# Moving layer norms, routing and scatters of an attention and mixture-of-experts kernel from its lead-in into its main slots

## The diff under test

Layer norms 2 to 7 move to slots 0, 1, 3, 4, 6 and 7; the routing to slots 9 to 17, with 13 of its steps on GpSimd; the scatters to slots 17 on, three a slot. Shared tiles 0 to 3 stand in the lead-in, 4 to 12 in slots 1 to 32, the last three in slots 114, 117 and 120; the routed tiles take two of every three slots from 42 to 99. HBM rows are zeroed by 13 small transfers in slots 2 to 14 in place of three large ones before the slots, and the last 11 slots' exponentials use four banks.

```diff
-    SH0 = -LEAD
-    RT0 = SH0 + 2 * SH_TILES
-    GATHER0 = RT0 + 2 * RT_TILES + 2
-    COMBINE0 = SLOTS - 16
-    ROUTE0 = -7
-    SCAT0 = -1
-    EARLY = BATCH // 2
+    SH_EARLY = 13
+    SH_AT = [-10, -8, -6, -4, 1, 4, 8, 12, 16, 20, 24, 28, 32, 114, 117, 120]
+    RT_AT = [42 + 3 * r // 2 for r in range(RT_TILES)]
+    TILE_AT = SH_AT[:SH_EARLY] + RT_AT + SH_AT[SH_EARLY:]
+    GATHER0 = RT_AT[-1] + 3
+    COMBINE_AT = [GATHER0 + 6 + 3 * b for b in range(BATCH - 1)]
+    LN_AT = [None, None, 0, 1, 3, 4, 6, 7]
+    PREFIX_AT = 13
+    SCAT0 = 17
+    FILL0, FILLS, FILL_ROWS = 2, 13, 6
+    RING4 = 4 * (SLOTS - LEAD + 1)
...
+        def st_bank(n):
+            return ST[n % 2] if n < RING4 or n % 4 < 2 else S[n % 2]
...
-        R_IDX1, R_IDX2, R_EXP, R_STEPS = 38, 39, 42, 42
+        R_HOT, R_IDX, R_STEPS = 14, 38, 41
+        R_DVE = {n: 36 + n if n < 14 else 50 + n - 14 for n in range(19)} | {
+            24: 58, 25: 59, 34: 64, 35: 65, 36: 66, 37: 67, 38: 68, 39: 69, 40: 70}
+        R_POOL = {n: 13 if n < 24 else 14 for n in (19, 20, 21, 22, 23, 26, 27, 28, 29, 30, 31, 32, 33)}
...
                 if slot >= SCAT0:
-                    for i in range(4):
+                    for _ in range(3):
                         if scat < TOPK * NT:
-                            gp.wait_ge(s_mx, 4 * (slot + LEAD) + 1 + i)
                             scatter(scat)
...
-            for b in range(1, EARLY):
-                normalise(b)
-                copy_xT(b)
+            copy_xT(1)
+            gate_exp(0, 2, O)
...
                     if k == 1:
...
-                        x = EARLY + slot + LEAD
-                        if x < BATCH:
+                        x = norm_at(slot)
+                        if x is not None:
                             normalise(x)
...
-                    if slot >= ROUTE0:
-                        for _ in range(2):
-                            if step < R_STEPS:
-                                route(step)
-                                step += 1
+                    for n in range(R_STEPS):
+                        if R_DVE.get(n) == 4 * slot + k:
+                            route(n)
...
-                        pe.wait_ge(s_rt, R_POS)
-                if n >= 2:
+                if n >= RING4 + 4:
+                    pe.wait_ge(s_p, n - 3)
+                elif n >= RING4 + 2:
+                    pe.wait_ge(s_mx, 4 * SLOTS)
+                elif n >= 2:
                     pe.wait_ge(s_p, n - 1)
...
-                mm(ST[n % 2][:, :], kop[b % 2][at:at + BAND, c, t * P:(t + 1) * P], qop[b % 2][at:at + BAND, c, :],
+                mm(st_bank(n)[:, :], kop[b % 2][at:at + BAND, c, t * P:(t + 1) * P], qop[b % 2][at:at + BAND, c, :],
                    start=True, stop=True, tile_position=(at, 0)).then_inc(s_st, 1)
```

More of the change, by code:

```diff
@@ L68, in differential_attention_moe_block, with routed, shared, norm_at @@
     ys = nc.dram_tensor("ys", (ROWS, D), f32, kind="Internal").ap()
-    def tile_slot(j):
-        return SH0 + 2 * j if j < SH_TILES else RT0 + 2 * (j - SH_TILES)
     def tile_at(slot):
[L74 to L78, removed]
+        return TILE_AT.index(slot) if slot in TILE_AT else None
+    def routed(j):
+        return j - SH_EARLY if j is not None and SH_EARLY <= j < SH_EARLY + RT_TILES else None
+    def shared(j):
+        if j is None or routed(j) is not None:
+            return None
+        return j if j < SH_EARLY else j - RT_TILES
+    def norm_at(slot):
+        return LN_AT.index(slot) if slot in LN_AT else None
     ctx = ExitStack()
@@ L105, in differential_attention_moe_block @@
         wsh = sb("wsh", [P, 3 * FF])
-        wrt = [sb(f"wrt{i}", [P, 3 * FF]) for i in range(NW)]
+        wrt_all = sb("wrt_all", [P, NW * 3 * FF])
+        wrt = [wrt_all[:, i * 3 * FF:(i + 1) * 3 * FF] for i in range(NW)]
         base = sb("base", [P, NT, D])
@@ L141, in differential_attention_moe_block, with scratch @@
         ysb = [sb(f"ysb{i}", [P, 2, D]) for i in range(2)]
-        eg, gate = [nT[:, i * NT * E:(i + 1) * NT * E].rearrange("p (i e) -> p i e", e=E) for i in range(2)]
-        hot1, hot2 = [oT[1][:, i * NT * E:(i + 1) * NT * E].rearrange("p (i e) -> p i e", e=E) for i in range(2)]
+        def scratch(at, blocks):
+            return wrt_all[:, at * NT * E:(at + blocks) * NT * E].rearrange("p (i e) -> p i e", e=E)
+        eg, gate, hot1, hot2 = [scratch(i, 1) for i in range(4)]
+        scan = [scratch(6, 2), scratch(4, 2)]
+        pre = scratch(8, 1)
         cand = sb("cand", [P, NT, E])
         hot = sb("hot", [P, NT, E])
-        scan = [o_n[i][:, :, :].rearrange("p t (i e) -> p (t i) e", e=E) for i in range(2)]
         rank = sb("rank", [P, E])
@@ L256, in _ @@
             sp.dma_start(woT[:, :], wo).then_inc(s_small, 16)
+            sp.dma_start(wsh[:, :], wexp[E]).then_inc(s_wsh, 16)
             load_x(2)
-            load_x(3)
-            sp.dma_start(wsh[:, :], wexp[E]).then_inc(s_wsh, 16)
-            load_x(4)
             sp.wait_ge(s_pads, 2)
             lay_half(0, 0)
-            load_x(5)
             lay_half(0, 1)
-            load_x(6)
-            load_x(7)
+            for b in range(3, BATCH):
+                load_x(b)
             sp.wait_ge(s_ones, 1)
@@ L274, in _ @@
             sp.wait_ge(s_pz, 1)
[L275 to L278, removed]
             for slot in range(-LEAD, SLOTS + POST):
@@ L293, in _, with over @@
                     lay_m(2 * (b + 1))
[L294 to L301, removed]
+                if FILL0 <= slot < FILL0 + FILLS:
+                    sp.dma_start(xs.rearrange("(p n r) d -> n p r d", p=P, n=FILLS)[slot - FILL0],
+                                 xst[0][:, 0:1, :].to_broadcast([P, FILL_ROWS, D])).then_inc(s_fill, 16)
+                r = routed(tile_at(slot + 3))
+                if r is not None:
+                    load_tile(r)
+                r = routed(tile_at(slot - 2))
+                if r is not None:
+                    store_y(r)
+                if slot - 1 in COMBINE_AT:
+                    store_out(COMBINE_AT.index(slot - 1))
             store_out(BATCH - 1)
             sp.wait_ge(s_out, 16 * BATCH)
+        def over(col, width):
+            return col.unsqueeze(2).to_broadcast([col.shape[0], col.shape[1], width])
         @block.gpsimd
@@ L369, in gather, with route @@
                     gp.wait_ge(s_v, BATCH)
+                if b == BATCH - 1 and t == 0 and k == 0:
+                    gp.wait_ge(s_h3, TILES)
                 G.indirect_dma_start(gbuf[b][:, k, t, :], None, ys[:, :],
                                      bass.IndirectOffsetOnAxis(ap=slot_i[:, k, QT * b + t:QT * b + t + 1], axis=0)).then_inc(s_g[b], 16)
+            def route(n):
+                gp.wait_ge(s_rt, n)
+                if n == 19:
+                    gp.wait_ge(s_pc, 1)
+                if 19 <= n < 24:
+                    a, c, d = scan[(n - 19) % 2], scan[(n - 18) % 2], 1 << (n - 19)
+                    G.tensor_tensor(c[:, NT:2 * NT, :], a[:, NT:2 * NT, :], a[:, NT - d:2 * NT - d, :], ALU.add).then_inc(s_rt, 1)
+                if 26 <= n < 29:
+                    a, c, d = ecnt[(n - 26) % 2], ecnt[(n - 25) % 2], 1 << (n - 26)
+                    G.tensor_tensor(c[:, E:2 * E], a[:, E:2 * E], a[:, E - d:2 * E - d], ALU.add).then_inc(s_rt, 1)
+                if n == 29:
+                    G.tensor_scalar(ebase[:, :], ecnt[1][:, E - 1:2 * E - 1], float(TOK), None, ALU.mult).then_inc(s_rt, 1)
+                if n == 30:
+                    G.tensor_tensor(cand[:, :, :], scan[1][:, NT - 1:2 * NT - 1, :],
+                                    ebase[:, :].unsqueeze(1).to_broadcast([P, NT, E]), ALU.add).then_inc(s_rt, 1)
+                if n == 31:
+                    G.tensor_tensor(cand[:, :, :], pre[:, :, :], cand[:, :, :], ALU.add).then_inc(s_rt, 1)
+                if n == 32:
+                    G.tensor_tensor(hot1[:, :, :], hot1[:, :, :], cand[:, :, :], ALU.mult).then_inc(s_rt, 1)
+                if n == 33:
+                    G.tensor_tensor(hot2[:, :, :], hot2[:, :, :], cand[:, :, :], ALU.mult).then_inc(s_rt, 1)
             G.memset(qop[0][:, :, :].bitcast(f32), 0.0).then_inc(s_pads, 1)
@@ L402, in _ @@
                 G.memset(ecnt[i][:, 0:E], 0.0).then_inc(s_rset, 1)
-            for b in range(1, BATCH):
-                add_bias(b)
+            gp.wait_ge(s_rset, 6)
             scat, gath = 0, 0
@@ L408, in _ @@
                 b, s = slot // QUADS, slot % QUADS
+                x = norm_at(slot)
+                if x is not None:
+                    ln_pow(x)
+                x = norm_at(slot - 1)
+                if x is not None:
+                    add_bias(x)
                 if s == 2 and 1 <= b:
@@ L414, in _ @@
                     unpack(b, (s - 6) // 4)
+                for n in range(R_STEPS):
+                    if R_POOL.get(n) == slot:
+                        route(n)
                 if slot >= SCAT0:
-                    for i in range(4):
```

(157 more changed lines are left out.)

73 lines of the change are left out of this document (22 added, 51 removed).

## The computation

```python
def attn(x, Wq, Wk, Wv, norm_w, Wo, bo, diff_weight):   # x: 8 x 512 x 128, 8 heads, two maps each, F = 8
    qs = (x @ Wq.T).reshape(b, s, H, 2, F); ks = (x @ Wk.T).reshape(b, s, H, 2, F)
    vs = (x @ Wv.T).reshape(b, s, H, DH)
    atts = softmax(einsum('bqhif,bkhif->ibhqk', qs, ks) * F ** -0.5, axis=-1)
    o = einsum('bhqk,bkhe->bqhe', atts[0] - diff_weight * atts[1], vs)
    rms = rsqrt(mean(o * o, axis=(-2, -1), keepdims=True) + eps)
    return ((o * rms * norm_w).reshape(b, s, e) @ Wo.T + bo) * (1.0 - diff_weight)

def ffn(x, Wg, Ws1, Ws3, Ws2, We1, We3, We2):           # 8 routed experts, top 2, one shared
    gates = sigmoid(x @ Wg)
    vals, idx = top_k(gates, 2); vals = vals / vals.sum(-1, keepdims=True)
    w = zeros((T, E)).at[arange(T)[:, None], idx].add(vals)
    shared = silu(x @ Ws1) * (x @ Ws3) @ Ws2
    h = silu(einsum('td,edf->tef', x, We1)) * einsum('td,edf->tef', x, We3)
    return (shared + einsum('tef,efd,te->td', h, We2, w)) / 3

xn = layernorm(x)
out = x + attn(xn, ...) + ffn(xn, ...)
```

## Where the time went without the edit

| | before |
|---|---|
| time, median of three runs (lowest to highest) | 785.25 us (783.96 to 790.8) |
| profiled execution: time, span | 785.06 us, 783.3 us |
| busy: TensorE, VectorE, ScalarE, GpSimd | 85%, 63%, 52%, 27% |

### One profiled run, no edit

The page is one execution under the profiler, slowest core; times in us unless marked ns, Lnnn a source line. Parts: engine busy times, 40 slices in busy tenths (PEclk is TensorE's granted clock), DMA queues, the critical chain, the costliest instruction groups (busy, mean ns, idle before and its releaser), DMA issues.

```text
span 783.3 us, 11104 instructions
## 1 busy us (share of the span) xinstructions
PE 667.4 (85%) x3570; PEld 350.9 (45%) x3570; DVE 493.0 (63%) x1039; ACT 410.9 (52%) x799; POOL 212.9 (27%) x274
## 2 busy tenths in 40 slices
PE   6666778879899999999999999999999867658685
PEld 5544445435455555555545554555455323223122
DVE  5565976556487677766776776768677545446222
ACT  3321003445466666667666766666667444435453
POOL 4652006667620001000100010001000464546501
PEclk8575757989899999999999999999999788777658
DMA  4443002122140414232413342333232011112200
GB/s 147 112 185 131 0 4 93 44 70 71 40 139 20 145 46 144 70 122 81 124 63 122 94 124 67 123 92 102 77 114 69 28 36 30 31 44 68 62 27 15
DMA packets 41714, 62.15 MB, mean 79 GB/s; under 512 B 7032, under 2 KB 25592, under 8 KB 41272
## 3 DMA queue, kind: packets, MB, share of 16 engines
q1 hardware_dynamic: 37560, 53.04, 21.5%
q0 software_dynamic: 4096, 8.40, 3.7%
HBM read 27.46 MB, written 16.52 MB: 56 GB/s over the span
## 4 chain that ended last, share of the span: by engine, by line
PE 67%; DVE 16%; issue 10%; ACT 3%; another core or an unknown queue 2%; POOL 1%; DMA 1%; SPq 0%; DVEq 0%; ACTq 0%
PE ST L959 15%; PE F L1004 13%; PE O L973 13%; PE F L1015 8%; PE S L945 6%; DVE rowmax L696 6%; DVE ub L718 3%; DVE hid L727 3%; PE F L918 1%; PE F L882 1%; ACT probs L518 1%; ACT xn L434 1%; PE F L887 1%; PE F L934 1%
## 5 line engine op out<-in xcount | busy, mean ns | idle before, releaser
L696 DVE TENSOR_REDUCE rowmax<-S 128x1 f32<-128x512 f32 x512 | 339.7, 682 | 215.7 <-PE S L945 172.9
L518 ACT ACTIVATE probs<-ST 128x512 f32<-128x512 f32 x512 | 279.2, 594 | 109.9 <-PE ST L959 90.3
L959 PE MATMUL ST<-qop,kop 64*128 64x512 f32 x512 | 204.2, 482 | 44.6 <-issue 29.2
L945 PE MATMUL S<-kop,qop 62*128 62x512 f32 x512 | 211.1, 495 | 16.4 <-DVE rowmax L696 14.2
L959 PEld LDWEIGHTS ST<-qop,kop 64*128 64x128 f32 x512 | 82.2, 196 | 156.8 <-issue 96.6
L973 PE MATMUL O<-probs,vop 128*32 128x512 f32 x1024 | 150.4, 657 | 0.0
L336 POOL TENSOR_SCALAR o_inv<-o_inv,ndw 128x8 f32<-128x8 f32 x32 | 10.3, 322 | 404.5 <-DVE o_inv L742 404.4
L945 PEld LDWEIGHTS S<-kop,qop 62*128 62x128 f32 x512 | 84.7, 196 | 39.8 <-DVE rowmax L696 32.9
L358 POOL DMA_INDIRECT xs<-xn,slot_i x64 | 61.9, 967 | 86.2 <-DVE rowmax L696 72.2
L1004 PE MATMUL F<-xsT,wrt 128*128 128x256 f32 x312 | 77.8, 392 | 0.0
L1004 PEld LDWEIGHTS F<-xsT,wrt 128*128 128x128 f32 x312 | 56.1, 189 | 18.7 <-issue 12.6
(11 more groups left out here) (131 smaller groups left out, 564.4 us busy)
## 6 DMA issues: line engine op xcount, KB each, us to landing
wrt<-in_wexp SPq DMA_DIRECT2D x39, 384.0 KB, 3.1
qop<-qparts SPq DMA_DIRECT2D x64, 128.0 KB
kop<-kparts SPq DMA_DIRECT2D x64, 128.0 KB
xs<-probs SPq DMA_DIRECT2D x3, 1664.0 KB, 9.0
xst<-xs SPq DMA_DIRECT2D x39, 128.0 KB, 3.0
ys<-ysb SPq DMA_DIRECT2D x39, 128.0 KB, 1.7
base<-in_x SPq DMA_DIRECT2D x8, 256.0 KB, 3.4
out_x<-base SPq DMA_DIRECT2D x8, 256.0 KB
```

The source lines that it names most:

```text
L518: A(probs[:, n % NP, :], ST[n % 2][:, :], ACT.Exp, scale=SCALE).then_inc(s_p, 1)
L696: V.reduce_max(rowmax[hf][:, 1 - k % 2, q // 2 % HC, (2 * q + k // 2) % QT:(2 * q + k // 2) % QT + 1], S[n % 2][:, :], AX).then_inc(s_mx, 1)
L945: mm(S[n % 2][:, :], qop[b % 2][at:at + TERMS, c, t * P:(t + 1) * P], kop[b % 2][at:at + TERMS, c, :], start=True, stop=True, tile_positio ...
L959: mm(ST[n % 2][:, :], kop[b % 2][at:at + BAND, c, t * P:(t + 1) * P], qop[b % 2][at:at + BAND, c, :], start=True, stop=True, tile_position ...
```

## Timing with the edit

The edit cost 4.2% of the run time.

The changed kernel took 824.77 us (median of ten runs, 812.08 to 830.45), the kernel before 786.75 us beside it (780.78 to 792.13): a ratio of 1.0425, 95% interval 1.0357 to 1.0494. It is slower by some 4%.

What follows compares the result with a forecast made beforehand. The prediction split the time into a lead-in, a stretch limited by TensorE, and a tail without feed-forward tiles. Lead-in 85, slots 0 to 41 196, slots 42 to 99 304 and tail 170 gave 755, stated as 750 us, range 728 to 772.

Steps and rivals of the forecast that it cites:

- The lead-in: Twelve slots before slot 0, holding row maxima and four tiles after the change: 56 us, slot 0 beginning near 85, 38 earlier.
- Slots 0 to 41: After the lead-in, now with nine tiles and six norms: 140 + 26 + 20 + 10 = 196 us, before about 220.
- the 20 us of stalls beside the scatters: In slots 0 to 41: stalls while rows are scattered, 20 us before the change and again in the 196 forecast.
- the 10 us put down for the norms: In slots 0 to 41: the six layer norms moved there, 10 us of the 196 forecast.
- One tile costs 2.85 us wherever it is put: In the steady stretch: a tile costs about 2.85 us anywhere; packing two in three slots moves work and removes none.
- The price of a slot without a tile: In the steady stretch: a slot without a tile takes 3.33 us where nothing stalls it.
- The tail: From slot 100 on: 167 us before; three shared tiles add 9, four banks may return as much at most; 170 in the sum.
- The sum: Whole kernel: 85 + 196 + 304 + 170 = 755 us, stated as 750 because the lead-in's price is on the high side.
- The named way to the other side: Sparser slots 0 to 41 lose full clock: about 265 us, not 196, kernel some 820; slower by over 1% had chance 0.04.

## Afterwards

### Why the prediction was wrong

The main cause of the slowdown: two waits that the change brings in cost some 40 us, and the medians differ by 38 (824.77 against 786.75 us). The change drops the wait that spaced GpSimd's scatters by the row maxima, so that they go out in runs of twelve, near whose end TensorE's results reach the other engines up to 10 us late; with that wait put back, slots 16 to 40 fell from 142.5 to 121.8 us. And it packs routed tiles so that one tile's transposition stands in the way of another's product; with the transposition moved, slots 40 to 100 fell from 344.0 to 325.4 us. With both, the rest of the change ran at 0.9963 of the kernel before (783.18 us), against 1.0425 for the whole change. So the two waits are what made the kernel slower. They are not the whole miss: without them it is still 33 us above the 750 forecast, with 211.7 us in slots 0 to 40 for a forecast of 189, and 325.3 in slots 40 to 100 for 311.

- **The lead-in (right).** Its twelve slots were to take 56 us and slot 0 to begin near 85; from the first score block to slot 0 they took 54.06 (75.61 - 21.55). Slot 0 began at 76.8, for 123.9 before, because the first score block also came 7.3 us earlier (21.55 for 28.89), which was not forecast. The prediction counted six layer norms in the lead-in's slots; they held four, and two of the six that moved had stood ahead of them.
- **Slots 0 to 41 (wrong, the first failed step).** They were forecast at 196 us, with the 20 us of stalls beside the scatters carried over from the kernel before as if they belonged to the scatters' number. On slots 0 to 40 that is 189; 229.4 were measured, 40 more. The stalls depend on the spacing. The lines that took the wait out were in the diff and entered no term of the sum: without scatters slots 16 to 40 took 108.4 us, so the scatters cost 34 there, and 21 of these went when the wait was put back. With the wait taken out of the kernel before, and nothing else, its slots 0 to 16 rose from 95.7 to 127.8 us and the whole by 3.5%. The sign stood in the trace of the kernel before: its gathers, which no wait spaced, ran in twelves, and at each run ScalarE waited 5.7 to 7.1 us for TensorE. The scatters' cost above the 20 us allowed is 14 of the 40. Another 14 is the price of a slot, below. The last 12 lie in slots 0 to 16, which took 86.9 us for some 75 with no scatter in them; no run shows why, nor what the 10 us put down for the norms were worth.
- **"One tile costs 2.85 us wherever it is put" (wrong, the second failed step).** Slots 40 to 100 were to take 311 us at that price; they took 344.0. The price came from tiles in every second slot, where the transposition of a tile's rows is copied out of its bank in a slot without a product. In neighbouring slots TensorE waited for that copy 19 times, 16.7 us for matmuls. With the transposition moved into the tile's own slot it waited 1.0 us, and the stretch took 325.4. That is 18.6 of the 33 us; the other 14.7 are open. The Trainium skill, "Perfetto Trace Analysis", section "Matmuls", advises that independent matmul groups rotate through different PSUM banks, so that emptying one overlaps the next group. The trace agrees: the product waited for the emptying of the bank that it shared with the next tile's transposition.
- **The price of a slot without a tile (too low).** 3.33 us was read between two starts, and between them stands a slot with no projection and no transposition of the attention. Such slots did take 3.33 to 3.34 us, but eleven of sixteen hold such a step. Without scatters, nine of them that held no work of a tile took 44.6 us for a price of 30.0, and slots 16 to 40 as a whole 108.4 for 94.
- **The tail (right within 8 us).** From slot 100 on 170 us were forecast and 162.1 measured, where the kernel before took 164.5. Three more tiles were to add 9 us, and the four banks of the last exponentials to give back as much at most; no run separates the two, and kernels alike there differ by 11.
- **The sum.** 755 - 8 (lead-in) + 40 (slots 0 to 40) + 33 (40 to 100) - 8 (tail) = 812, the profiled span.
- **The named way to the other side.** Sparser slots that lose the full clock were to give 820 us. The time came out so, which is luck, for the mechanism did not: without scatters the sparse slots 16 to 40 ran at a clock of 0.97. The low clock of the changed kernel, 0.84 there, came with the scatters.

What makes a run of scatters hold up TensorE's results is open: the traces tell that the consumers' waits end late, not whether the matmuls or their signals were late. Two explanations find no support in the trace of the changed kernel. Want of transfer capacity: through the last 6 us of its longest hold the DMA engines were 13% and then 6% busy. Loading of instructions: none were moved by DMA between 243 and 272 us, around that hold. It was not tried with transfers that are not indirect, nor were the gathers spaced.

### What to carry to other kernels

A wait that guards no data may still be the one that spaces transfers: before it is dropped, look at what its engine will then issue back to back, and whether the trace already shows other engines' waits growing near the end of such runs. A price read from one slot holds for what that slot contains: count what the others hold besides. A price of moved work holds only at the density where it was read; when units of work move from alternate slots into neighbouring ones, follow each buffer that both use through two of them in a row.

### What the runs showed of the hardware that was not expected

Indirect transfers issued back to back by GpSimd, one each 1.26 us, hold up what other engines receive from TensorE: near the end of a run of twelve scatters VectorE waited 8.93 us, in a run of 28 it waited 18.97 us. Three runs of eight left waits of 3.5 to 3.7 us. The same waits stand beside gathers: in the kernel before ScalarE waited 5.7 to 7.1 us at each run of twelve, though no run spaced those.

After the wait of 8.93 us, through which TensorE had issued nothing from 259.2 us on, it went on at a granted clock of 0.50, the lower level of 1.2 GHz: 0.79 us for a score matmul that took 0.49.

The Trainium skill, "SBUF — State Buffer", section "SBUF: two separate sides", states that on the engines' side contention comes only at the port that GpSimd and VectorE share, and that TensorE and ScalarE never wait there. No run here tests that: what ScalarE stood still for, 9.63 us long, was a result of TensorE.
